# Last phase of the feed-forward product computed bank by bank, with the norm's statistics over three quarters of a row taken beside it

## The chip, the cores and the metric

The kernel runs on all 8 cores of one Trainium2 chip (trn2), the same program on each, without traffic between the cores. The metric is the device time of one execution in microseconds (us), that of the slowest core.

## The reference, cut to what matters

One transformer layer with the norm behind each half, on x of 1 x 8192 x 2048 in fp32. Each core has 1024 tokens.

```python
q, k, v = x @ Wq.T, x @ Wk.T, x @ Wv.T          # reshaped to (B, S, 16 heads, 128)
scores = einsum('bshd,bsgd->bshg', q, k) / sqrt(128)   # heads against heads of one token
out = einsum('bshg,bsgd->bshd', softmax(scores), v)
x = layernorm(x + out @ Wo.T)
result = x @ base_w.T + base_b                  # 2048 x 2048
gate = the two largest of softmax(x @ router_w.T + router_b), scaled to sum 1
lora_out = sum over 8 experts of gate * (x @ lora_A) @ lora_B
x = layernorm(x + result + 2 * lora_out)        # (x - mean) / sqrt(var + 1e-5), over 2048 columns
```

## The kernel before

Five products of 1024 x 2048 by 2048 x 2048 (MQ, MK, MV, MO, MF) follow each other. Each is made with a Strassen-like scheme of seven quadrant products (P1 to P7), each in two column halves, so each of the five has 14 phases (`NPH`), and a phase has 4 steps, s = 0 to 3. A step `t` takes one weight tile of 128 x 1024 and one input tile of the same size. Both are split into a high and a low part in a shorter format: ScalarE casts the high part (`weight_high`, `split_high`), VectorE subtracts it from the source for the low part (`weight_low`, `split_low`), and TensorE makes three matmuls for each product (`unit`). The last residual is folded in the weights, by an identity added on their diagonal. Two weight slots alternate, so `weight_high(w)` waits until the step before the last has been multiplied (semaphore `mm`), and TensorE waits for `w_lo`.

A phase fills four PSUM banks of 512 columns, each for 128 tokens. `unit(m, t, j, first, last)` makes six matmuls into bank j. Four units make a step, so before the change all four banks of a phase are completed in its fourth step. Phases alternate between banks 0 to 3 and 4 to 7. When a phase is done, VectorE adds the banks into accumulators in SBUF (`AC`) in two halves (`evict`). In four of MF's products the gated low-rank part is added with four more matmuls into the same banks (`low_rank_out`), at the end of step 3.

The last phase of all is f = 69 (MF, ph 13, product P3, column half 1). It completes the columns 1536 to 2047 of the last 512 tokens, that is the last quarter of four blocks of 128 rows, which the program calls n = 12 to 15. `rows(n)` is a view of `AC` with 4 x 512 columns. The columns 0 to 1535 of these rows are complete when phase 12 has been evicted.

The norm of a block of rows is made in three parts. `row_sums(n)` on VectorE adds the bias over 2048 columns, with the sum as accumulator output, and makes minus the mean (`NEGMU`). `deviations(n)` on ScalarE takes the square of the row less its mean, with the sum of squares as accumulator output, and then the root. `normalise(n)` on VectorE takes the reciprocal, and scales the row in place. SyncE then stores the block, 1 MB (`store_rows`). Blocks 8 to 11 are done beside phases 12 and 13. For blocks 12 to 15 there are, behind the last phase, four `row_sums`, then four `normalise`, with four `deviations` on ScalarE. A drain stands between an instruction and one that reads its small result on the same engine.

Each engine runs a program of its own in written order: a loop over t, at each t the tables `SUMS_AT`, `s_at`, `sum_at` tell what else is done. SyncE has one queue.

Of the kernel before, what the change touches and what calls it, by code (L numbers as in the profile page):

```python
# [10 lines left out]
ALU = mybir.AluOpType  # L11
# [72 lines left out]
def build_nc():  # L84
# [20 lines left out]
    def prod(f):  # L105
        return ORDER[f // NPH][f % NPH][0]
# [89 lines left out]
    with contextlib.ExitStack() as ctx:  # L196
# [18 lines left out]
        STD = sbuf("STD", 8)  # L215
        RSTD = sbuf("RSTD", 8)
        GS = sbuf("GS", 160)
        PS = ctx.enter_context(nc.psum_tensor("PS", [128, 4096], F32))

        def xq(m, i, j, p=None):  # L220
# [14 lines left out]
              for n, o in enumerate((0, 0, 2048, 0, 0, 2048, 0, 2048))]  # L235
# [12 lines left out]
                  "at_out", "av_mm", "av_out", "bd_zero", "bd_fill", "ln_sum", "ln_std",  # L248
                  "ln_nrm", "lt_mm", "lt_out", "la_ld", "la_diff", "lra_mm", "lra_out",
                  "g_dd", "g_exp", "g_mid", "gt_mm", "gt_out", "lb0_ld", "lb1e_ld", "lb1_ld",  # L250
                  "lb_diff", "bias_ld"]
                 + [f"x11_{p}" for p in range(4)] + [f"raw{k}" for k in range(4)]
                 + [f"traw{k}" for k in range(4)] + [f"xt{n}" for n in range(8)]
                 + [f"pst{z}{q}" for z in range(4) for q in range(2)]
# [47 lines left out]
        def _(sync):  # L302
# [94 lines left out]
            for t in range(NPAIR):  # L397
# [65 lines left out]
                    sync.dma_start(out=BIAS, in_=d_bb[:]).then_inc(S["bias_ld"], 16)  # L463
                if m == MF and ph == 13 and s >= 1:
                    store_rows(8 + s - 1)
            for n in range(11, 16):
                store_rows(n)
            for n in range(8):
                sync.wait_ge(S[f"out{n}"], 16)


        @block.tensor
        def _(pe):
# [76 lines left out]
            def low_rank_out(f):  # L550

                pi, q = prod(f), cols(f)
                mid = MIDT[0] if pi in (P2, P3) else MIDT[1]
                pe.wait_ge(S["gt_out"], 1 if pi in (P2, P3) else 2)
                if pi == P2:
                    pe.wait_ge(S["lb0_ld"], 16)
                    lb = LB_L0
                elif pi == P4:
                    pe.wait_ge(S["lb_diff"], 1)
                    lb = LB_L0  # L560
                else:
                    pe.wait_ge(S["lb1_ld"], 16)
                    lb = LB_L1
                for tb in range(4):
                    inst = pe.matmul(bank(4 * (f % 2) + tb), mid[:, tb * 128:(tb + 1) * 128],  # L565
                                     lb[:, q * 512:(q + 1) * 512], start=False, stop=True)
                return inst

            def beside(m, ph, u):
# [20 lines left out]
            for t in range(NPAIR):  # L590
                f, s = t // 4, t % 4
                m, ph = f // NPH, f % NPH
                if s == 0 and f >= 2:

                    if prod(f - 2) == P1:
                        pe.wait_ge(S["ev_act"], ((f - 2) // NPH) * 2 + cols(f - 2) + 1)
                    else:
                        pe.wait_ge(S["ev_dve"], evicted_dve(f - 2))
                    for kind in OUT:
                        n = out_count(kind, (f - 1) // NPH, (f - 1) % NPH)  # L600
                        if n:
                            pe.wait_ge(S[OUT[kind]], n)
                pe.wait_ge(S["w_lo"], t + 1)
                pe.wait_ge(S["s_lo"], 4 * group_of[f] + s + 1)
                lora = m == MF and prod(f) in (P2, P3, P7, P4)
                for j in range(4):
                    inst = unit(m, t, j, s == 0, s == 3 and not lora)
                    if j < 3:
                        beside(m, ph, s * 4 + j)
                if lora and s == 3:  # L610
                    inst = low_rank_out(f)
                inst.then_inc(S["mm"], 1)
                beside(m, ph, s * 4 + 3)


        @block.scalar
        def _(act):
# [90 lines left out]
            def deviations(n):  # L708
# [8 lines left out]
                act.activation(out=STD[:, c:c + 1], in_=SSQ[:, c:c + 1], func=AF.Sqrt,  # L717
                               scale=1.0 / D, bias=EPSV[:]).then_inc(S["ln_std"], 1)

            def take_features(k, bk):  # L720
                n, j = LT_OF[k]
                act.wait_ge(S["lt_mm"], k + 1)
                if k == 0:

                    act.wait_ge(S["s_lo"], s_group(MO, P7) + 4)
                if k == 8:

                    act.wait_ge(S["s_lo"], s_group(MO, P3) + 4)
                tb, o = n % 4, (8192 if n < 4 else 0) + j * 4096
                act.copy(out=XR[:, o:o + 4096].rearrange(  # L730
                             "p (k t) -> p k t", k=8)[:, :, tb * 128:(tb + 1) * 128],
                         in_=bank(bk, 2).rearrange("p (k t) -> p k t", k=8),
                         ).then_inc(S["lt_out"], 1)
# [19 lines left out]
            for t in range(-1, NPAIR):  # L753
# [29 lines left out]
                    arrange_q(2 * ph + (s + 1) // 2)  # L783
                if m == MF and (ph, s) in ((1, 2), (6, 0)):
                    gate_exponential(0 if ph == 1 else 1)
            for n in range(12, 16):
                deviations(n)


        @block.gpsimd  # L790
# [19 lines left out]
        def _(dve):  # L810
# [139 lines left out]
            def row_sums(n):  # L950
# [5 lines left out]
                else:  # L956
# [8 lines left out]
                dve.tensor_scalar(NEGMU[:, c:c + 1], SUMS[:, c:c + 1], -1.0 / D, None,  # L965
                                  op0=ALU.mult).then_inc(S["ln_sum"], 1)

            def normalise(n):
                c = n % 8
                r = rows(n)  # L970
# [54 lines left out]
                                  op=ALU.mult).then_inc(S["g_mid"], 1)  # L1025

            dve.memset(EPSV[:], EPS).then_inc(S["set_up"], 1)
            for t in range(-2, NPAIR + 2):
                f, s = t // 4, t % 4
                m, ph = f // NPH, f % NPH  # L1030
                if t + 2 < NPAIR:
# [2 lines left out]
                    weight_low(t + 1)  # L1034


                if t >= 4 and s < 2 and prod(f - 1) != P1:
                    if (m, ph) in ((MV, 0), (MV, 11), (MO, 0)):
                        for h in range(2 - 2 * s):
                            evict(f - 1, h)  # L1040
# [25 lines left out]
                if m == MF and (ph, s) == (4, 2):  # L1066
# [1 line left out]
                    dve.wait_ge(S["lb1e_ld"], 16)  # L1068
                    dve.tensor_tensor(LB_L0, LB_L0, LB_L1E,
                                      op=ALU.subtract).then_inc(S["lb_diff"], 1)  # L1070
            for n in range(12, 16):
                row_sums(n)
            for n in range(12, 16):
                normalise(n)

    return nc

# [49 lines left out]
```

## Time and profile before

| | us |
|---|---|
| time, median of 2 runs (lowest, highest) | 1743.35 (1740.4, 1746.3) |
| the profiled execution's own time | 1742.33 |
| its span, first to last instruction, slowest core (core 7) | 1740.8 |
| spans of the eight cores | 1729.8 to 1740.8 |
| mean granted TensorE clock, share of full speed | 0.985 to 0.989 |

The profiled execution takes 1.5 us more than its span; its time lies between the two others. All windows below are of core 7, in us from the start of its span.

### The profile page before, as it was taken

The page shows a single profiled execution, that of the slowest core. Times are in us where ns is not written, and L with a number is a line of the kernel's source. Part 1 is how long each engine was busy: PE and PEld are TensorE (multiplying, and loading weights), DVE is VectorE, ACT ScalarE, POOL GpSimd, SP SyncE. Part 2 cuts the span into 40 slices and gives each one's busy share as a digit, 9 for nine tenths or more (in the row PEclk, how much of TensorE's full clock was granted, in tenths as well). Part 3 has the DMA queues.
Part 4 walks back from the last instruction along what each step waited for, and adds up shares of the span by engine and source line. Part 5 has one row for each costly group of instructions (what it writes and reads, how often), then busy time and mean ns, then how long its engine had stood idle before and what let it go on. Part 6 is the DMA issues. An engine that isn't in the chain of part 4 may idle for free.

```text
span 1740.8 us, 21643 instructions; the slowest of 8 cores (1729.8 to 1740.8 us)
## 1 busy us (share of the span) xinstructions
PE 1670.1 (96%) x7688; PEld 1382.3 (79%) x7688; DVE 1142.5 (66%) x1145; ACT 626.6 (36%) x682; POOL 36.4 (2%) x69
## 2 busy tenths in 40 slices
PE   7999999999999989899999999999999999999993
PEld 5888888888888868788888778888888778877772
DVE  2587666558766646576686363888776337689674
ACT  3333322333332225354433233333345432333242
POOL 0000000000000000000002111000000000000000
PEclk9999999999999999999999999999999999999997
DMA  9565297846529876766246553433545223233423
GB/s 281 156 186 145 72 239 218 230 120 184 147 72 235 247 230 158 205 204 219 97 146 223 164 182 125 154 137 128 195 146 183 97 81 137 85 119 128 165 102 140
DMA packets 104298, 282.07 MB, mean 162 GB/s; under 512 B 8192, under 2 KB 41088, under 8 KB 100864
## 3 DMA queue, kind: packets, MB, share of 16 engines
q1 hardware_dynamic: 104192, 280.68, 52.2%
q8 instruction: 64, 1.05, 0.2%
q14 instruction: 42, 0.34, 0.1%
HBM read 247.09 MB, written 33.55 MB: 161 GB/s over the span
## 4 chain that ended last, share of the span: by engine, by line
PE 87%; DVE 4%; DMA 4%; issue 2%; ACT 1%; DVEq 1%; SPq 0%; POOL 0%; ACTq 0%; POOLq 0%
PE PS L490 80%; DMA MISC<-k_rows 2%; PE PS L508 2%; PE PS L565 2%; PE PS L499 2%; PE PS L537 1%; DVE AC L853 1%; PE PS L521 1%; DMA MISC<-v_rows 1%; DVE SR L920 1%; ACT SR L650 1%; DVE AC L961 1%; DMA XR<-xq 0%; DMA v_rows<-AC 0%; DVE TW L830 0%
## 5 line engine op out<-in xcount | busy, mean ns | idle before, releaser
L490 PE MATMUL PS<-WH,SR 128*128 128x512 f32 x4032 | 939.8, 393 | 5.6 <-DVE SR L920 2.8
L490 PEld LDWEIGHTS PS<-WH,SR 128*128 128x128 f32 x4032 | 755.1, 189 | 166.1 <-issue 11.7
L490 PE MATMUL PS<-SR,WH 128*128 128x512 f32 x2688 | 611.4, 390 | 12.1 <-DVE SR L920 12.1
L490 PEld LDWEIGHTS PS<-SR,WH 128*128 128x128 f32 x2688 | 505.8, 188 | 117.3 <-issue 12.0
L625 ACT CAST WH<-TW 128x1024 fp32r<-128x1024 f32 x160 | 168.9, 1055 | 580.4 <-PE PS L490 550.8
L835 DVE TENSOR_TENSOR WH<-WR,WH 128x1024 fp32r<-128x1024 f32 x120 | 146.9, 1224 | 317.0 <-ACT WH L625 317.0
L835 DVE TENSOR_TENSOR WH<-TW,WH 128x1024 fp32r<-128x1024 f32 x160 | 196.0, 1225 | 225.7 <-ACT WH L625 225.7
L625 ACT CAST WH<-WR 128x1024 fp32r<-128x1024 f32 x120 | 126.5, 1054 | 404.2 <-PE PS L490 386.0
L920 DVE TENSOR_TENSOR SR<-XR,SR 128x1024 fp32r<-128x1024 f32 x200 | 244.1, 1220 | 11.5 <-ACT SR L650 11.4
L650 ACT CAST SR<-XR 128x1024 fp32r<-128x1024 f32 x200 | 209.5, 1048 | 7.2 <-DMA XR<-xq 7.1
L830 DVE TENSOR_TENSOR TW<-WR,TW 128x1024 f32<-128x1024 f32 x160 | 195.4, 1221 | 9.0 <-DMA WR<-wk 2.3
L853 DVE TENSOR_TENSOR AC<-PS,AC 128x1024 f32<-128x1024 f32 x160 | 191.0, 1216 | 12.0 <-PE PS L565 12.0
L499 PE MATMUL PS<-MISC 128*128 128x128 f32 x256 | 34.7, 293 | 13.5 <-DMA MISC<-k_rows 12.9
L499 PEld LDWEIGHTS PS<-MISC 128*128 128x128 f32 x256 | 33.7, 208 | 16.0 <-issue 15.1
L508 PEld LDWEIGHTS PS<-MISC 128*128 128x128 f32 x256 | 32.3, 200 | 8.1 <-issue 7.2
L508 PE MATMUL PS<-MISC 128*128 128x128 f32 x256 | 33.2, 285 | 5.6 <-DMA MISC<-v_rows 4.4
L805 POOL COPY MISC<-AC 32x256 f32<-32x256 f32 x60 | 33.6, 561 | 197.9 <-PE PS L508 196.0
L537 PEld LDWEIGHTS PS<-MISC,XR 128*128 128x128 f32 x256 | 30.8, 190 | 0.6
L537 PE MATMUL PS<-MISC,XR 128*128 128x136 f32 x256 | 30.9, 279 | 0.0
L703 ACT COPY XR<-PS 128x1024 f32<-128x1024 f32 x16 | 16.3, 1016 | 31.8 <-PE PS L508 31.8
L685 ACT COPY AC<-PS 32x256 f32<-32x256 f32 x64 | 23.4, 366 | 11.3 <-PE PS L499 10.6
L899 DVE TENSOR_TENSOR XR<-XR 128x1024 f32<-128x1024 f32 x20 | 24.4, 1218 | 0.0
(72 smaller groups left out, 386.2 us busy)
## 6 DMA issues: line engine op xcount, KB each, us to landing
WR<-wq SPq DMA_DIRECT2D x56, 512.0 KB, 7.5
WR<-wk SPq DMA_DIRECT2D x56, 512.0 KB, 6.9
WR<-wv SPq DMA_DIRECT2D x56, 512.0 KB, 6.3
WR<-wo SPq DMA_DIRECT2D x56, 512.0 KB, 4.1
WR<-bw SPq DMA_DIRECT2D x56, 512.0 KB, 3.4
XR<-xq SPq DMA_DIRECT2D x40, 512.0 KB, 11.7
TW<-wq SPq DMA_DIRECT2D x16, 512.0 KB, 6.5
q_rows<-AC SPq DMA_DIRECT2D x8, 1024.0 KB, 7.3
```

What stands on the lines that cost most here:

```text
L490: inst = pe.matmul(out, stat, mov, start=(first and c == 0 and n == 0), stop=(last and c == 1 and n == 2))
L499: inst = pe.matmul(PS[:, bk * 512 + u * 128:bk * 512 + (u + 1) * 128], QS[:, u * 128:(u + 1) * 128], kv[:, 8 * u:8 * u + 8], start=(u % 4 ...
L508: inst = pe.matmul(PS[:, bk * 512 + u * 128:bk * 512 + (u + 1) * 128], VT[b % 2][:, u * 128:(u + 1) * 128], BD[:, u * 128:(u + 1) * 128], ...
L537: inst = pe.matmul(bank(bk)[:, 0:136], XR[:, o:o + 128], LARW[:, kc * 136:(kc + 1) * 136], start=(kc == 0), stop=(kc == 15))
L565: inst = pe.matmul(bank(4 * (f % 2) + tb), mid[:, tb * 128:(tb + 1) * 128], lb[:, q * 512:(q + 1) * 512], start=False, stop=True)
L625: act.copy(out=wslot(w, 0).bitcast(F32R), in_=w_source(w)).then_inc(S["w_hi"], 1)
L650: act.copy(out=slot(x, 0).bitcast(F32R), in_=s_source(x)).then_inc(S["s_hi"], 1)
L805: inst = pool.tensor_copy(out=b3[r, :, 32 * d:32 * d + 32], in_=a3[r])
L830: inst = dve.tensor_tensor(tsum(w), ring(w), tsum(w), op=ALU.subtract)
L835: dve.tensor_sub(wslot(w, 1).bitcast(F32R), w_source(w), wslot(w, 0).bitcast(F32R)).then_inc(S["w_lo"], 1)
L853: return dve.tensor_tensor(a, ps, b, op=ALU.add)
L920: dve.tensor_sub(slot(x, 1).bitcast(F32R), s_source(x), slot(x, 0).bitcast(F32R)).then_inc(S["s_lo"], 1)
```

## The change

TensorE, last phase: steps 0 and 1 stay as they were. The four matmuls of `low_rank_out` follow step 1 instead of step 3. The eight units of steps 2 and 3 are no longer made step by step but in the order bank 0 and bank 1 of step 2, bank 0 and bank 1 of step 3, then bank 2 and bank 3, each through both steps. A new semaphore, `last_mm`, counts each completed bank. All matmuls remain, in the same number.

VectorE, beside the last phase: `part_sums(n)` for n = 12 to 15 adds the bias and sums over columns 0 to 1535 and makes minus the mean of these. One more instruction adds the bias to the last quarter of all four blocks at once. Behind the phase: the two evictions of 128 x 1024 and the four `row_sums` are gone. For each block `last_sums(n)` adds the bank of 128 x 512 to the last quarter, with its sum, and makes the mean of the whole row and what is to be added to the squares in five instructions of one column; `last_normalise(n)` scales in two halves of 1024 columns. Blocks 12 and 13 go together, then 14, then 15.

ScalarE: `part_squares(n)` squares 1536 columns, beside the phase; `last_deviations(n)` squares the other 512 and takes the root, with bias from `LASTS`.

SyncE: blocks 12 to 15 are stored in halves of 512 KB, eight in place of four of 1 MB.

```diff
+            store_rows(11)
+            for n in range(12, 16):
+                for a in (0, 2):
+                    sync.wait_ge(S["ln_nrm"], 12 + 2 * (n - 12) + a // 2 + 1)
+                    sync.dma_start(out=d_out[first_token(n):first_token(n) + 128,
+                                             a * 512:(a + 2) * 512].rearrange(
+                        "p (a e) -> p a e", a=2), in_=rows(n)[:, a:a + 2, :]
+                        ).then_inc(S[f"out{n - 8}"], 16)
...
+                if f == 5 * NPH - 1 and s >= 2:
+                    continue
...
-                if lora and s == 3:
+                if lora and s == (1 if f == 5 * NPH - 1 else 3):
                     inst = low_rank_out(f)
...
+            for j, t in ((0, NPAIR - 2), (1, NPAIR - 2), (0, NPAIR - 1), (1, NPAIR - 1),
+                         (2, NPAIR - 2), (2, NPAIR - 1), (3, NPAIR - 2), (3, NPAIR - 1)):
+                pe.wait_ge(S["w_lo"], t + 1)
+                inst = unit(MF, t, j, False, t == NPAIR - 1)
+                if t == NPAIR - 1:
+                    inst.then_inc(S["last_mm"], 1)
...
+            def part_squares(n):
+                act.wait_ge(S["part_sum"], n - 11)
+                act.drain()
+                c = n % 8
+                act.activation(out=JUNK[:, 0:1536].rearrange("p (a e) -> p a e", a=3),
+                               in_=rows(n)[:, 0:3, :], func=AF.Square, bias=NEGMU[:, c:c + 1],
+                               accum_out=SSQ[:, c:c + 1]).then_inc(S["ln_std"], 1)
+            def last_deviations(n):
+                c, i = n % 8, n - 12
+                act.wait_ge(S["last_sum"], 2 * i + 1)
+                act.drain()
+                act.activation(out=JUNK[:, 1536:2048], in_=rows(n)[:, 3, :], func=AF.Square,
+                               bias=NEGMU[:, c:c + 1], accum_out=LASTS[:, 4 + i:5 + i])
+                act.drain()
+                act.wait_ge(S["last_sum"], 2 * i + 2)
+                act.activation(out=STD[:, c:c + 1], in_=LASTS[:, 4 + i:5 + i], func=AF.Sqrt,
+                               scale=1.0 / D, bias=LASTS[:, 8 + i:9 + i]
+                               ).then_inc(S["last_dev"], 1)
...
+            def part_sums(n):
+                c = n % 8
+                r = rows(n)[:, 0:3, :]
+                dve.wait_ge(S["ev_dve"], evicted_dve(MF * NPH + 12))
+                dve.scalar_tensor_tensor(r, r, 1.0, BIAS[:, 0:1536].rearrange(
+                    "p (a e) -> p a e", a=3), op0=ALU.mult, op1=ALU.add,
+                    accum_out=SUMS[:, c:c + 1])
+                dve.drain()
+                dve.tensor_scalar(NEGMU[:, c:c + 1], SUMS[:, c:c + 1], -1.0 / 1536, None,
+                                  op0=ALU.mult).then_inc(S["part_sum"], 1)
+            def last_sums(n):
+                c, i = n % 8, n - 12
+                r = rows(n)[:, 3, :]
+                dve.wait_ge(S["last_mm"], i + 1)
+                dve.scalar_tensor_tensor(r, bank(4 + i), 1.0, r, op0=ALU.mult, op1=ALU.add,
+                                         accum_out=LASTS[:, i:i + 1]).then_inc(S["last_sum"], 1)
+                dve.drain()
+                dve.wait_ge(S["ln_std"], n + 1)
+                mu, d, nd = (LASTS[:, k + i:k + i + 1] for k in (12, 16, 20))
+                off = LASTS[:, 8 + i:9 + i]
+                dve.tensor_scalar(mu, SUMS[:, c:c + 1], LASTS[:, i:i + 1], -1.0 / D,
+                                  op0=ALU.add, op1=ALU.mult)
+                dve.tensor_scalar(off, SSQ[:, c:c + 1], 1.0 / D, EPS, op0=ALU.mult,
+                                  op1=ALU.add)
+                dve.drain()
+                dve.tensor_tensor(d, mu, NEGMU[:, c:c + 1], op=ALU.subtract)
+                dve.tensor_tensor(nd, NEGMU[:, c:c + 1], mu, op=ALU.subtract)
+                dve.drain()
+                dve.scalar_tensor_tensor(off, d, nd, off, op0=ALU.mult,
+                                         op1=ALU.add).then_inc(S["last_sum"], 1)
+            def last_normalise(n):
+                c, i = n % 8, n - 12
+                dve.wait_ge(S["last_dev"], i + 1)
+                dve.reciprocal(RSTD[:, c:c + 1], STD[:, c:c + 1])
+                dve.drain()
+                for a in (0, 2):
+                    r = rows(n)[:, a:a + 2, :]
+                    dve.tensor_scalar(r, r, LASTS[:, 12 + i:13 + i], RSTD[:, c:c + 1],
+                                      op0=ALU.add, op1=ALU.mult).then_inc(S["ln_nrm"], 1)
...
+                if (m, ph, s) == (MF, 13, 3):
+                    dve.wait_ge(S["bias_ld"], 16)
+                    u4 = acc(3, 1).rearrange("p (b e) -> p b e", b=4)
+                    dve.wait_ge(S["ev_dve"], evicted_dve(MF * NPH + 11))
+                    dve.tensor_tensor(u4, u4, BIAS[:, 1536:2048].unsqueeze(1)
+                                      .broadcast_to((128, 4, 512)), op=ALU.add)
+                if m == MF and ph == 13 and s >= 1:
+                    for n in {1: (12,), 2: (13, 14), 3: (15,)}[s]:
+                        part_sums(n)
+            for ns in ((12, 13), (14,), (15,)):
+                for n in ns:
+                    last_sums(n)
+                for n in ns:
+                    last_normalise(n)
```

The rows of the order below give the line, the instruction, what it writes and reads, and the semaphores that it waits for. On VectorE, from the last but one weight tile on, there stood before (`WH` is a weight slot, `WR` the loaded weights, `AC` the rows, `XR` the bias):

```order
L835 TENSOR_TENSOR WH<-WR,WH 128x1024 [waits w_hi]
L853 TENSOR_TENSOR AC<-PS,AC 128x1024 [waits mm]
L972 RECIPROCAL RSTD<-STD 128x1 [waits ln_std]
L974 TENSOR_SCALAR AC<-AC,NEGMU,RSTD 128x4x512
L835 TENSOR_TENSOR WH<-WR,WH 128x1024 [waits w_hi]
L853 TENSOR_TENSOR AC<-PS,AC 128x1024 [waits mm] x2
L961 SCALAR_TENSOR_TENSOR AC,SUMS<-AC,XR 128x4x512 [waits bias_ld,ev_dve]
L965 TENSOR_SCALAR NEGMU<-SUMS 128x1
```

and now there stand, at the same place:

```order
L1059 RECIPROCAL RSTD<-STD 128x1 [waits ln_std]
L1061 TENSOR_SCALAR AC<-AC,NEGMU,RSTD 128x4x512
L1016 SCALAR_TENSOR_TENSOR AC,SUMS<-AC,XR 128x3x512 [waits ev_dve]
L1020 TENSOR_SCALAR NEGMU<-SUMS 128x1
L878 TENSOR_TENSOR WH<-WR,WH 128x1024 [waits w_hi]
L1016 SCALAR_TENSOR_TENSOR AC,SUMS<-AC,XR 128x3x512 [waits ev_dve]
L1020 TENSOR_SCALAR NEGMU<-SUMS 128x1
L1016 SCALAR_TENSOR_TENSOR AC,SUMS<-AC,XR 128x3x512 [waits ev_dve]
L1020 TENSOR_SCALAR NEGMU<-SUMS 128x1
L1163 TENSOR_TENSOR AC<-AC,XR 128x2048 [waits bias_ld,ev_dve]
L1016 SCALAR_TENSOR_TENSOR AC,SUMS<-AC,XR 128x3x512 [waits ev_dve]
L1020 TENSOR_SCALAR NEGMU<-SUMS 128x1
```

One partial sum now stands ahead of the last weight tile's low part (L878), and three partial sums and the bias of the last quarters behind it; the evictions are gone. On VectorE the end of the program, from block 14 on, is now (`LASTS` holds the small values):

```order
L1028 SCALAR_TENSOR_TENSOR AC,LASTS<-PS,AC 128x512 [waits last_mm]
L1034 TENSOR_SCALAR LASTS<-SUMS,LASTS 128x1 [waits ln_std]
L1036 TENSOR_SCALAR LASTS<-SSQ 128x1
L1039 TENSOR_TENSOR LASTS<-LASTS,NEGMU 128x1
L1040 TENSOR_TENSOR LASTS<-NEGMU,LASTS 128x1
L1042 SCALAR_TENSOR_TENSOR LASTS<-LASTS 128x1
L1048 RECIPROCAL RSTD<-STD 128x1 [waits last_dev]
L1052 TENSOR_SCALAR AC<-AC,LASTS,RSTD 128x2x512 x2
```

Block 15 repeats these rows; before, all four blocks' sums stood ahead of the first reciprocal. On TensorE the end of the last phase, from step 1's matmuls on, was before (`L565` is the low-rank part):

```order
L490 MATMUL PS<-WH,SR 128x512 [waits w_lo,s_lo]
L490 MATMUL PS<-WH,SR 128x512 x23
L565 MATMUL PS<-XR,MISC 128x512 [waits gt_out,lb1_ld]
L565 MATMUL PS<-XR,MISC 128x512 x3
L196 UNCONDITIONAL_BRANCH
```

where the first two rows, a step of 24 matmuls, came three times (steps 1 to 3). Now it is:

```order
L499 MATMUL PS<-WH,SR 128x512 x23
L574 MATMUL PS<-XR,MISC 128x512 [waits gt_out,lb1_ld]
L574 MATMUL PS<-XR,MISC 128x512 x3
L499 MATMUL PS<-WH,SR 128x512 [waits w_lo,s_lo]
L499 MATMUL PS<-WH,SR 128x512 x5
L499 MATMUL PS<-WH,SR 128x512 [waits w_lo]
```

The low-rank matmuls moved ahead of two steps, and these are in eight units of six, each with a wait of its own.

## Rows read from the trace of the kernel before

**Rows 1.** The page's first line; the chain that ended last, 1690 to 1741 us

```profile
span 1740.8 us, 21643 instructions; the slowest of 8 cores (1729.8 to 1740.8 us)
...
by line: PE PS L490 38.7%; DVE AC L961 18.0%; DVEq L973 7.7%; PE PS L565 6.8%; issue 5.2%; DVE AC L974 3.0%; DVE AC L853 2.5%; DVE NEGMU L965 0.5%; DVE RSTD L972 0.3%; DVEq L960 0.2%; DVEq L964 0.1%; DVEq L865 0.0%; DVEq L958 0.0%
```

**Rows 2.** Timeline of the last 60 us: start us, us, engine, line, operation

```profile
1679.93 0.30 ACT L717 ACTIVATE STD<-SSQ,EPSV 128x1 f32<-128x1 f32 x1
1680.33 0.17 DVE L972 RECIPROCAL RSTD<-STD 128x1 f32<-128x1 f32 x1 [0.32 <-ACT STD L717]
...
1684.24 3.60 PE L565 MATMUL PS<-XR,MISC 128*128 128x512 f32 x8
1687.28 22.38 PE L490 MATMUL PS<-WH,SR 128*128 128x512 f32 x96
1698.24 1.34 DVE L974 TENSOR_SCALAR AC<-AC,NEGMU,RSTD 128x2048 f32<-128x2048 f32 x1
1698.86 1.06 ACT L625 CAST WH<-WR 128x1024 fp32r<-128x1024 f32 x1 [2.01 <-PE PS L490]
1700.02 1.23 DVE L835 TENSOR_TENSOR WH<-WR,WH 128x1024 fp32r<-128x1024 f32 x1 [0.43 <-ACT WH L625]
1709.49 3.60 PE L565 MATMUL PS<-XR,MISC 128*128 128x512 f32 x8
1713.19 2.35 DVE L853 TENSOR_TENSOR AC<-PS,AC 128x1024 f32<-128x1024 f32 x2 [11.95 <-PE PS L565]
1718.38 0.15 DVE L965 TENSOR_SCALAR NEGMU<-SUMS 128x1 f32<-128x1 f32 x1 [0.43 <-issue]
1718.55 2.29 DVE L961 SCALAR_TENSOR_TENSOR AC<-AC,XR 128x2048 f32<-128x2048 f32 x1
1721.11 2.29 DVE L961 SCALAR_TENSOR_TENSOR AC<-AC,XR 128x2048 f32<-128x2048 f32 x1
...
1726.38 1.34 DVE L974 TENSOR_SCALAR AC<-AC,NEGMU,RSTD 128x2048 f32<-128x2048 f32 x1
1727.87 1.35 DVE L974 TENSOR_SCALAR AC<-AC,NEGMU,RSTD 128x2048 f32<-128x2048 f32 x1
...
1730.87 1.34 DVE L974 TENSOR_SCALAR AC<-AC,NEGMU,RSTD 128x2048 f32<-128x2048 f32 x1
```

**Rows 3.** Stretches of the end: us, busy of PE, PEld, DVE, ACT, POOL; clock, DMA share, GB/s

```profile
1728.00:1729.00 1.00, 0.00 (x0) 0.00 (x0) 1.00 (x1) 0.68 (x3) 0.00 (x0) 0.50 0.03 10
1729.00:1730.00 1.00, 0.00 (x0) 0.00 (x0) 0.92 (x3) 0.00 (x0) 0.00 (x0) 0.50 1.01 383
...
1740.00:1740.80 0.80, 0.00 (x0) 0.00 (x0) 0.00 (x0) 0.00 (x0) 0.00 (x0) 0.50 0.04 13
```

**Rows 4.** All eight stores of rows, and the weight loads of MF: us from issue to landing

```profile
DMA to landing us min/median/max: 4.4/4.6/8.2
...
WR<-bw SPq DMA_DIRECT2D x56, 512.0 KB, 3.4
```

**Rows 5.** Groups by shape, 1660 to 1741 us: count, busy us, mean ns of one, idle before

```profile
L961 DVE SCALAR_TENSOR_TENSOR AC<-AC,XR 128x2048 f32<-128x2048 f32 x8 | 18.3, 2288 | 0.2
L713 ACT ACTIVATE XR<-AC,NEGMU 128x2048 f32<-128x2048 f32 x8 | 16.1, 2008 | 20.8 <-DVE NEGMU L965 20.5
L974 DVE TENSOR_SCALAR AC<-AC,NEGMU,RSTD 128x2048 f32<-128x2048 f32 x8 | 10.8, 1346 | 0.6
L965 DVE TENSOR_SCALAR NEGMU<-SUMS 128x1 f32<-128x1 f32 x8 | 1.2, 153 | 1.0 <-issue 0.4
```

**Rows 6.** Timeline of small VectorE instructions in the gates, some with a drain between

```profile
1399.56 0.16 DVE L1015 TENSOR_TENSOR GS<-GS 128x4 f32<-128x4 f32 x1
1399.64 0.18 DVE L1016 TENSOR_TENSOR GS<-GS 128x32 f32<-128x32 f32 x1
1399.90 0.19 DVE L1018 TENSOR_TENSOR GS<-GS 128x32 f32<-128x32 f32 x1
...
1400.43 0.70 DVE L1024 TENSOR_TENSOR MISC<-MISC,GS 128x512 f32<-128x512 f32 x1
```

More of the change, by code:

```diff
@@ L217, in build_nc @@
         GS = sbuf("GS", 160)
+        LASTS = sbuf("LASTS", 24)
         PS = ctx.enter_context(nc.psum_tensor("PS", [128, 4096], F32))
@@ L250, in build_nc @@
                   "g_dd", "g_exp", "g_mid", "gt_mm", "gt_out", "lb0_ld", "lb1e_ld", "lb1_ld",
-                  "lb_diff", "bias_ld"]
+                  "lb_diff", "bias_ld", "last_mm", "part_sum", "last_sum", "last_dev"]
                  + [f"x11_{p}" for p in range(4)] + [f"raw{k}" for k in range(4)]
@@ L465, in _ @@
                     store_rows(8 + s - 1)
-            for n in range(11, 16):
-                store_rows(n)
+            store_rows(11)
[6 more added lines that the diff above has]
+                        ).then_inc(S[f"out{n - 8}"], 16)
             for n in range(8):
-                sync.wait_ge(S[f"out{n}"], 16)
+                sync.wait_ge(S[f"out{n}"], 16 if n < 4 else 32)
         @block.tensor
@@ L565, in low_rank_out @@
                     inst = pe.matmul(bank(4 * (f % 2) + tb), mid[:, tb * 128:(tb + 1) * 128],
-                                     lb[:, q * 512:(q + 1) * 512], start=False, stop=True)
+                                     lb[:, q * 512:(q + 1) * 512], start=False,
+                                     stop=f < 5 * NPH - 1)
                 return inst
@@ L785, in _ @@
                     gate_exponential(0 if ph == 1 else 1)
+                if m == MF and ph == 13 and s >= 2:
+                    for n in range(12 if s == 2 else 13, 13 if s == 2 else 16):
+                        part_squares(n)
             for n in range(12, 16):
-                deviations(n)
+                last_deviations(n)
         @block.gpsimd
@@ L1027, in _ @@
             dve.memset(EPSV[:], EPS).then_inc(S["set_up"], 1)
-            for t in range(-2, NPAIR + 2):
+            for t in range(-2, NPAIR):
                 f, s = t // 4, t % 4
@@ L1034, in _ @@
                     weight_low(t + 1)
-                if t >= 4 and s < 2 and prod(f - 1) != P1:
+                if t >= 4 and s < 2 and prod(f - 1) != P1 and t < NPAIR:
                     if (m, ph) in ((MV, 0), (MV, 11), (MO, 0)):
@@ L1070, in _ @@
                                       op=ALU.subtract).then_inc(S["lb_diff"], 1)
[L1071 to L1074, printed above, removed]
+                if (m, ph, s) == (MF, 13, 3):
[12 more added lines that the diff above has]
+                    last_normalise(n)
     return nc
```

## The prediction

> **What bounds the kernel now.** I read the page's first line, then the chain that ended last, then the timeline from the last phase on, and last the stretches of the DMA. The span is 1740.8 us; in the last 50 us the chain is TensorE's matmuls (L490, L565) and then VectorE's (L961, L973, L974) [rows 1]. The timeline puts times to it: TensorE ends at 1709.49 + 3.60 = 1713.1, VectorE had then been idle for 11.95 us, starts its evictions at 1713.19, and ends with the fourth scaling at 1730.87 + 1.34 = 1732.2 [rows 2]. The DMA engines are silent until 1728.97 (a share of 0.03 in 1728 to 1729), full at 383 GB/s from then on, and done at 1740.03 (0.04 of the last 0.8 us) [rows 3]. So four stores of 1.05 MB take 11.06 us, 1.38 us for each half of one, and the end is set by two things in a row: the moment the first block is scaled (1726.38 + 1.34 = 1727.7), and the drain of the stores behind it. 1.25 us pass from the end of a scaling to its data, 0.75 us from the last data to the end of the span. What lies behind TensorE's end is 27.7 us. The change works on these, and on nothing before 1699.
>
> **TensorE.** No matmul is removed. The low-rank part moves ahead of steps 2 and 3. It costs the stream 1687.28 - 1684.24 = 3.04 us [rows 2] wherever it stands. A step of 24 matmuls is (1709.49 - 1687.28) / 4 = 5.55 us, a unit 1.39 us. Step 1 with its low-rank part now ends 3.04 us later, at 1701.4, and ScalarE's cast of the last weight tile waits for that. It began at 1698.86, 0.47 us behind the step; behind low-rank matmuls I take 0.65 us, as 1713.19 stands to 1709.49 + 3.04. So it starts at 1702.1, and VectorE's low part 1.16 us later as now [rows 2], done at 1704.5. TensorE wants it after two units of step 2, at 1701.4 + 2 x 1.39 = 1704.2, no longer after four. A wait of 0.3 us comes of it; it ends at 1713.4 instead of 1713.1. Bounds are 0 and, if VectorE gets to the low part only behind another partial sum, 2 us. Either costs nothing: the last bank is wanted last, at about 1721, below.
>
> **VectorE beside the last phase.** The row of 2048 columns takes 2.288 us, one of a single column 0.153 us [rows 5], which makes 1.76 us for 1536 columns. Drain, accumulator read and the small mean add 0.27 us: the sums at L961 start 2.56 us apart for 2.29 us of work [rows 2]. A partial sum thus takes 2.03 us. The first starts when block 11 is scaled (1698.24 + 1.34 = 1699.6) and ends at 1701.6, in time for the last low part (1703.25 to 1704.5), so it delays nothing. Two more end at 1708.5, the bias on the four last quarters (2048 columns, 2.29 us) at 1710.8, the fourth partial sum at 1712.9. Banks 0 and 1 are complete near 1706 and 1707 (1701.4 + 0.3, and three and four units), yet **VectorE has no hand free for them before 1712.9**. The order by banks brings nothing; what counts is that 4 x 2.03 + 2.29 = 10.4 us of work move to where VectorE was idle. ScalarE's squares of 1536 columns: (2.008 - 0.30) / 2048 per column on top of 0.30 is 1.58 us, each behind its sum, the last done at 1714.7, and VectorE asks for the first of them at 1713.7, when it has long been there.
>
> **VectorE behind it.** Per block, `last_sums`: 128 x 512 takes 0.70 us, by L1024. Its source here is PSUM, for which the evictions, 2.35 us for two of 1024 as for 2048 columns from SBUF, show no surcharge. Then the accumulator read and five small instructions. Behind a drain the next starts 0.26 us on, without one 0.08 us [rows 6], so 0.09 + 0.08 + 0.26 + 0.08 + 0.26 + 0.19 = 0.96; with the two waits I take 1.70 us. Bounds: 1.4 us without any drain showing, and 2.1 us if the 0.43 us gap that stands before one mean [rows 2] comes in each block. `last_normalise`: a scaling of 2048 columns comes every 1.49 us; 1024 columns are between half of 1.346 (0.67) and, by the line through L965's 0.153, 0.75 us, up to 0.81 if the fixed part is larger. I take 0.75 and 0.2 us for the second instruction: 1.70 us, with the first half ready 1.04 us in.
>
> Blocks 12 and 13 go together: sums until 1712.9 + 2 x 1.70 = 1716.3, scaled at 1718.0 and 1719.7. ScalarE finishes the squares of 15 at 1714.7, then takes 512 columns (0.73 us) and a root of 0.30 us for block 12, done at 1716.0, just ahead. For 14 and 15 nothing covers the way over ScalarE: 1.70 us of sums, then 0.10 us to reach it, the root, 0.10 us back (1680.33 - 1679.93 - 0.30) [rows 2], 0.5 us, then 1.70 us: 3.9 us each. Bounds of the way are 0.3 and 1.0 us, the latter if the squares also come behind the small instructions. VectorE ends at 1719.7 + 2 x 3.9 = **1727.5**, against 1732.2.
>
> **Stores.** The last block's halves are ready at 1726.8 and 1727.5. Data of the first flow from 1726.8 + 1.25 = 1728.05 to 1729.4, of the second to 1730.8, and the span ends 0.75 us on, at **1731.6**. The six earlier halves are issued at 1717.4, 1718.0, 1719.0, 1719.7, 1723.0 and 1723.7 and take 1.38 us each; they are through by 1726.4. The other floor, eight halves back to back behind the first, gives 1717.4 + 1.25 + 11.06 + 0.75 = 1730.5, a microsecond less. SyncE issues in 0.5 us each, and nothing else is queued there.
>
> The sum: 1740.8 - 1731.6 = **9.2 us** less. Against the profiled execution, 1742.33 - 9.2 = 1733.1; against the median of 1743.35, 1734.2. I put 1733.6.
>
> **A rule against the change.** A store of 1 MB takes at least 4.4 us to land and a weight load of half that size 3.4 us [rows 4]: three quarters of the time for half the bytes, when alone. DMA: Bandwidth & Descriptors, section Bandwidth, Measured, of the Trainium skill asks for transfers of 1 MiB or more for three quarters of the peak, and the section on the anatomy of a DMA fits 2.0 us plus bytes by 436 GB/s, an estimate of 3.2 us for a half; eight in single file would be 26 us. By that alone the span would end near 1743, and the change would lose 2 us. The trace speaks against single file: four stores issued 1.5 us apart flowed without a gap at 383 GB/s [rows 3].
>
> **Rivals.**
> *The small steps cost more* (25 in 100). Five one-column instructions for each block, waits between VectorE and ScalarE, and code run for the first time: at the upper bounds 4 x 0.4 + 2 x 0.5 = 2.6 us more, and with half a microsecond for each of two last halves that don't overlap, 3.6 us. It gives 1736 to 1738. For it speaks the 0.43 us gap, against it that this gap stood there once in four.
> *A shorter tail* (10 in 100). Drains hidden, way over ScalarE 0.3 us: 4 x 0.3 + 2 x 0.2 = 1.6 us, but the floor of the stores moves only with the first half, by 0.6 us. It gives 1731.5 to 1732.5.
> *The half stores go in single file, and it ends slower* (4 in 100). Eight stores, each with the 3.4 us of a 512 KB load [rows 4], from 1717.4: 1744.6, which is 3.8 us later than now, 1746 in all. The point from which it decides is (1740.8 - 1717.4) / 8 = 2.9 us for each half.
> *The change doesn't do what it says* (5 in 100): the partial sums don't fit beside the phase, because VectorE reaches them late or TensorE's wait for the last low part grows to several us. Each us of VectorE's lateness is one of the end; two partial sums left outside, 4 us, give 1737.6.
>
> **How the numbers follow.** The forecast (56 in 100) has 1733.6 with about 1.5 us either side from the bounds. The runs of one kernel lie from 1740.4 to 1746.3, so a median may be 2 to 3 us off by itself. The range reaches over the first two rivals and that spread: 1729.5 to 1739.5. The 2% that a measurement can tell from no change is 35 us, more than the whole tail of 27.7 us, so no case reaches it: 1 in 100 each way for something unseen.
>
> **What the profile will show.** Right: VectorE busy nearly without gap from 1699.6 to about 1727.5 (before, idle from 1701.25 to 1713.19); the first L1028 at 1712.9, not at 1706; L1028 to the next block's L1028 1.7 us for 12 to 13, 3.9 us for 14 to 15; a half store's data in 1.4 us; TensorE's end at 1713.4. Wrong would be: the first L1028 near 1707, so that the order of banks counts; gaps of over 1 us before L1048; data of the halves with pauses while several are issued; or a TensorE end beyond 1721, which would put it back on the path.

## The result and the profile after

| | before | changed |
|---|---|---|
| median of all runs (lowest), us | 1741.98 of 17 (1740.1) | 1735.97 of 18 (1731.42) |
| profiled execution, its span | 1742.33, 1740.8 | 1735.62, 1734.1 |
| ratio, 95% interval | | 0.9956 (0.994 to 0.9971) |

The ratio is 7.7 us of 1742, 5 to 10.4 us. The forecast was 9.2 us less, a ratio of 0.9947, and a time of 1733.6; the measured 1735.97 lies in the stated range. A bound of 2% would call it no change; the interval lies wholly below 1. The ratio leaves out the executions in which a die ran at a lower clock; on two of the three other chips on which the experiments ran, even the executions that count are some 1% longer for that reason, so only ratios and tails (which show nothing of it: TensorE's end in them varies by 0.22 us or less over the cores of an execution) are set against the table.

Spans vary by 11 and 14 us over the cores of these two executions, nearly all of it ahead of the last phase. What the change moves is read much closer from **the tail**: from the start of TensorE's low-rank matmuls of phase 12, which the change leaves alone, to the end of the core's span. On core 7 before it starts at 1684.24 [rows 2]. The medians over eight cores, in us from the tail's start:

| | TensorE ends | VectorE ends | span ends |
|---|---|---|---|
| before | 28.85 | 47.97 | 56.65 (56.56 to 56.97) |
| changed | 33.53 | 43.43 | 47.25 (47.21 to 47.92) |

The tail is 9.4 us shorter. On core 7 it is 56.56 - 47.27 = 9.29 us, though the spans differ by 6.7, because this tail starts 2.59 us later (1686.83). So times of the changed kernel below stand 2.6 us late against the prediction's. The timeline of core 7 after, start us, us, engine, line, operation; it answers to [rows 2]:

```profile
1686.83 3.60 PE L574 MATMUL PS<-XR,MISC 128*128 128x512 f32 x8
...
1701.20 3.60 PE L574 MATMUL PS<-XR,MISC 128*128 128x512 f32 x8
1702.09 1.75 DVE L1016 SCALAR_TENSOR_TENSOR AC<-AC,XR 128x1536 f32<-128x1536 f32 x1
...
1704.89 1.04 ACT L644 CAST WH<-WR 128x1024 fp32r<-128x1024 f32 x1 [5.45 <-PE PS L574]
1706.04 1.23 DVE L878 TENSOR_TENSOR WH<-WR,WH 128x1024 fp32r<-128x1024 f32 x1 [1.95 <-ACT WH L644]
1707.62 12.73 PE L499 MATMUL PS<-WH,SR 128*128 128x512 f32 x48 [2.82 <-DVE WH L878]
1709.37 0.15 DVE L1020 TENSOR_SCALAR NEGMU<-SUMS 128x1 f32<-128x1 f32 x1 [0.43 <-issue]
1711.49 2.29 DVE L1163 TENSOR_TENSOR AC<-AC,XR 128x2048 f32<-128x2048 f32 x1
1713.70 1.75 DVE L1016 SCALAR_TENSOR_TENSOR AC<-AC,XR 128x1536 f32<-128x1536 f32 x1
1715.64 0.69 DVE L1028 SCALAR_TENSOR_TENSOR AC<-PS,AC 128x512 f32<-128x512 f32 x1
1717.31 0.69 DVE L1028 SCALAR_TENSOR_TENSOR AC<-PS,AC 128x512 f32<-128x512 f32 x1
1719.20 1.53 DVE L1052 TENSOR_SCALAR AC<-AC,LASTS,RSTD 128x1024 f32<-128x1024 f32 x2
1722.34 0.68 DVE L1028 SCALAR_TENSOR_TENSOR AC<-PS,AC 128x512 f32<-128x512 f32 x1
1724.57 0.16 DVE L1048 RECIPROCAL RSTD<-STD 128x1 f32<-128x1 f32 x1 [0.49 <-ACT STD L756]
1726.27 0.68 DVE L1028 SCALAR_TENSOR_TENSOR AC<-PS,AC 128x512 f32<-128x512 f32 x1
1728.74 1.53 DVE L1052 TENSOR_SCALAR AC<-AC,LASTS,RSTD 128x1024 f32<-128x1024 f32 x2
```

The reader is to see VectorE busy from 1702.09 until the first bank is taken (L1028) at 1715.64, but for 1.95 us ahead of the last low part (L878) and 0.43 us ahead of one mean (L1020), then 1.67 us to the next block and 3.93 us from block 14 to 15. TensorE's row of 48 matmuls carries a wait of 2.82 us. The stretches of the same core; columns as in [rows 3]:

```profile
1710.00:1711.00 1.00, 1.00 (x4) 0.81 (x3) 1.00 (x1) 1.00 (x1) 0.00 (x0) 0.50 0.04 8
1711.00:1712.00 1.00, 1.00 (x5) 0.81 (x5) 0.90 (x4) 0.73 (x3) 0.00 (x0) 1.00 0.00 0
...
1721.00:1722.00 1.00, 0.00 (x0) 0.00 (x0) 1.00 (x2) 0.00 (x0) 0.00 (x0) 1.00 1.00 367
...
1728.00:1729.00 1.00, 0.00 (x0) 0.00 (x0) 0.43 (x3) 0.30 (x1) 0.00 (x0) 0.50 1.03 387
1729.00:1730.00 1.00, 0.00 (x0) 0.00 (x0) 1.00 (x2) 0.00 (x0) 0.00 (x0) 0.50 0.38 137
1730.00:1731.00 1.00, 0.00 (x0) 0.00 (x0) 0.27 (x1) 0.00 (x0) 0.00 (x0) 0.50 0.49 188
1731.00:1732.00 1.00, 0.00 (x0) 0.00 (x0) 0.00 (x0) 0.00 (x0) 0.00 (x0) 0.50 1.02 375
```

The half stores of this core flow at 352 to 387 GB/s side by side, with one gap of 1.1 us in 1729 to 1731: the DMA waits for block 15 and is no longer the bound by itself. Behind TensorE's wait its granted clock is at the half level (1.2 GHz) until 1711, at the full one (2.4 GHz) from then on. The view of the waits of VectorE, 1700 to 1734 us (who waited, for whom, us in all, times, longest):

```profile
DVE WH L878 <- ACT WH L644: 2.0, 1, 2.0
DVE RSTD L1048 <- ACT STD L756: 1.0, 2, 0.5
DVE LASTS L1034 <- issue: 0.7, 4, 0.2
DVE NEGMU L1020 <- issue: 0.4, 1, 0.4
```

### The profile page after: what moved, and what is told of

It is laid out like the page before. It is cut to its first block, busy times and chain, and to the rows that moved or that the text cites. A ratio compares the mean times of both kernels' runs of the same rounds, so it can differ in the third digit from the quotient of the medians.

```text
span 1734.1 us, 21730 instructions; the slowest of 8 cores (1720.4 to 1734.1 us)
## 1 busy us (share of the span) xinstructions
PE 1674.2 (97%) x7688; PEld 1385.6 (80%) x7688; DVE 1146.5 (66%) x1176; ACT 628.0 (36%) x690; POOL 37.8 (2%) x69
## 4 chain that ended last, share of the span: by engine, by line
PE 87%; DVE 4%; DMA 3%; DVEq 2%; issue 2%; ACT 1%; SPq 0%; POOL 0%; ACTq 0%; POOLq 0%
PE PS L499 80%; DMA MISC<-k_rows 2%; PE PS L574 2%; PE PS L517 2%; PE PS L508 2%; PE PS L546 1%; DVE AC L896 1%; PE PS L530 1%; DVE SR L963 1%; ACT SR L669 1%; DMA MISC<-v_rows 1%; DMA XR<-xq 0%; DVE TW L873 0%; DVE XR L957 0%; DVEq L1019 0%
## 5 line engine op out<-in xcount | busy, mean ns | idle before, releaser
L878 DVE TENSOR_TENSOR WH<-WR,WH 128x1024 fp32r<-128x1024 f32 x120 | 146.9, 1224 | 318.7 <-ACT WH L644 318.7
L878 DVE TENSOR_TENSOR WH<-TW,WH 128x1024 fp32r<-128x1024 f32 x160 | 196.1, 1225 | 232.6 <-ACT WH L644 232.6
```

What stands on the lines that cost most here:

```text
L878: dve.tensor_sub(wslot(w, 1).bitcast(F32R), w_source(w), wslot(w, 0).bitcast(F32R)).then_inc(S["w_lo"], 1)
```

## The experiments

All numbers are in us from the tail's start, medians over the eight cores of one profiled execution. VectorE's end varies by 0.05 us or less over the cores of an execution, the span's end by 0.15 to 2 us. Where a ratio of times is not given below, the run has too few executions for one, and only its tail is read; step_order is a single execution.

| run | TensorE ends | VectorE ends | span ends | expected |
|---|---|---|---|---|
| half_stores_alone | 28.85 | 48.73 | 56.02 | 56.1 |
| whole_stores | 33.50 | 43.43 | 48.25 | 48.1 |
| waits_at_units | 29.13 | 43.44 | 47.66 | 47.25 |
| step_order | 28.89 | 43.43 | 48.03 | 47.3 to 47.7 |
| bank_order_alone | 29.13 | 42.39 | 51.16 | 50 |
| interleaved | 33.50 | 42.26 | 47.30 | 46.2 |
| bias_early | 29.25 | 39.93 | 45.17 | 44.1 |
| two_whole_blocks | 29.13 | 38.95 | 45.05 | 42.6 |
| changed_again | 33.49 | 43.43 | 47.56 | 47.2 |
| two_whole_again | 29.12 | 38.96 | 45.06 | 45 |

**Half stores in the kernel before.**

```diff
-                dve.tensor_scalar(r, r, NEGMU[:, c:c + 1], ...).then_inc(S["ln_nrm"], 1)
+                    for a in (0, 2):
+                        dve.tensor_scalar(r[:, a:a + 2, :], ...).then_inc(S["ln_nrm"], 1)
```

> The kernel before, with only this: blocks 12 to 15 are scaled in two halves of 1024 columns and stored in eight halves of 512 KB. The tail is counted from the start of the low-rank matmuls of phase 12 on TensorE to the end of the core's span, median of the eight cores: 56.65 us in the kernel before, 47.25 us in the changed one. Theory (stores overlap, the end is the first store plus 11.06 us of data): the first half is ready about 0.5 us earlier, tail 56.1 us. Rival (half stores go in single file, 3.4 us each): tail about 70 us.

The tail is 0.6 us shorter at 56.02 (on the cores 55.79 to 57.33), and VectorE 0.76 us later. Single file, the slower rival, is ruled out: it wanted 70.

**Whole stores in the changed kernel.**

```diff
-                for a in (0, 2):
-                    sync.wait_ge(S["ln_nrm"], 12 + 2 * (n - 12) + a // 2 + 1)
+                sync.wait_ge(S["ln_nrm"], 12 + 2 * (n - 12) + 2)
```

> The changed kernel, but each of blocks 12 to 15 is stored at once, 1 MB, when both its halves are scaled. Theory: only the last block counts, whose data take 2.77 us behind the last scaling instead of what is left of two halves of 1.38 us; tail 0.7 to 0.9 us longer than the changed kernel's 47.25 us, 48.1 us. Rival (halves are a cost, since each carries its own fixed time): tail shorter than 47.25 us.

48.25: the halves bring 1.0 us by the median of the cores. It is what the last block alone explains: 43.43 + 1.25 + 2.77 + 0.75 = 48.2.

**TensorE's waits at the units.**

```diff
+                if f == 5 * NPH - 1 and s >= 2:
+                    continue
                 pe.wait_ge(S["w_lo"], t + 1)
                 pe.wait_ge(S["s_lo"], 4 * group_of[f] + s + 1)
                 lora = m == MF and prod(f) in (P2, P3, P7, P4)
-                if f == 5 * NPH - 1 and s >= 2:
-                    continue
...
                 pe.wait_ge(S["w_lo"], t + 1)
+                pe.wait_ge(S["s_lo"], 4 * group_of[5 * NPH - 1] + t % 4 + 1)
                 inst = unit(MF, t, j, False, t == NPAIR - 1)
```

> The changed kernel, but TensorE's waits for the two last weight tiles stand at the units alone. In the changed one they also stand ahead of the skip in the loop, so TensorE idles 2.82 us for the last low part before the first of the eight units, and its granted clock falls to half until 1711 us. Theory: it ends about 4 us earlier, 29.4 us after the tail's start instead of 33.5, VectorE's last instruction stays at 43.4 us and the tail at 47.25 us, since VectorE comes to the banks late anyway. Rival (the stall is on the path): the tail is 2 to 4 us shorter.

TensorE ends 4.4 us earlier, and VectorE's end moves by 0.01 us. The timeline of core 1 of this run, columns as above, shows no wait ahead of the 48 matmuls:

```profile
1714.96 3.60 PE L574 MATMUL PS<-XR,MISC 128*128 128x512 f32 x8
1718.00 11.73 PE L499 MATMUL PS<-WH,SR 128*128 128x512 f32 x48
...
1719.81 1.23 DVE L879 TENSOR_TENSOR WH<-WR,WH 128x1024 fp32r<-128x1024 f32 x1 [1.96 <-ACT WH L645]
```

and this stretch its clock at the full level:

```profile
1721.00:1723.00 2.00, 2.00 (x10) 1.44 (x9) 1.71 (x3) 0.46 (x2) 0.00 (x0) 1.00 0.00 0
```

The stall is off the path. The span's end is spread over 47.21 to 48.27, its lowest as in the changed kernel.

**Step order.** TensorE's waits stand as in waits_at_units, so its end is early here too.

```diff
-            for j, t in ((0, NPAIR - 2), (1, NPAIR - 2), (0, NPAIR - 1), ...):
+            for j, t in [(j, t) for t in (NPAIR - 2, NPAIR - 1) for j in range(4)]:
```

> As the run with the waits at the units, but the eight units stand step by step again (four banks of step 2, then four of step 3), so all banks are completed in TensorE's last 5.6 us. All partial sums stay. Theory: VectorE asks for the first bank 28.8 us after the tail's start; bank 0 is then complete since 25.3 or so, bank 3 since 29.5, long before it is wanted. VectorE's last instruction stays at 43.4 us, tail 47.3 to 47.7 us. Rival (the order by banks carries part of the gain): tail longer by 1 us or more.

VectorE ends at 43.43 again. The span's end, 47.25 to 49.04 over the cores, misses the 47.3 to 47.7 by the median; it is 0.4 us above the run before by the median, which is less than its spread, and its lowest is that of the changed kernel. With the partial sums in place and TensorE not stalled, the order by banks brings nothing to VectorE.

**Bank order without partial sums.** It leaves TensorE as in waits_at_units.

```diff
+            for n in range(12, 16):
+                r = rows(n)[:, 3, :]
+                dve.wait_ge(S["last_mm"], n - 11)
+                dve.tensor_tensor(r, bank(4 + n - 12), r, op=ALU.add)
+                dve.drain()
+                row_sums(n)
+            for n in range(12, 16):
+                normalise(n)
```

> TensorE as in the run with the waits at the units; the rest as before the change: no partial sums or squares, for each block as its bank is complete one add of 128 x 512 and the sums over 2048 columns, then four whole scalings and four stores of 1 MB. Theory: the order by banks and the partial sums replace each other. Without partial sums VectorE is idle when the first bank is complete; sums start about 21.5 us after the tail's start instead of 29, four times 3.3 us, first scaling about 6.5 us earlier, tail about 50 us. Rival (the order by banks gives nothing in itself): tail 56.6 us.

5.5 us of the 9.4 come without any partial sum and with whole stores, 1.2 us fewer than I worked out. The timeline of core 1 (tail from 1678.66) shows why: the first bank is taken at 22.4 us, not 21.5, and a block takes 3.4 us (the first 3.7), not 3.3:

```profile
1701.08 0.69 DVE L1153 TENSOR_TENSOR AC<-PS,AC 128x512 f32<-128x512 f32 x1 [1.98 <-PE PS L493]
1701.98 2.29 DVE L996 SCALAR_TENSOR_TENSOR AC<-AC,XR 128x2048 f32<-128x2048 f32 x1 [0.21 <-issue]
...
1708.20 0.69 DVE L1153 TENSOR_TENSOR AC<-PS,AC 128x512 f32<-128x512 f32 x1
...
1711.58 0.69 DVE L1153 TENSOR_TENSOR AC<-PS,AC 128x512 f32<-128x512 f32 x1
...
1715.20 1.35 DVE L1053 TENSOR_SCALAR AC<-AC,NEGMU,RSTD 128x2048 f32<-128x2048 f32 x1
```

Set beside step_order, which has the partial sums without the order (VectorE's end at 43.43, tail 48.03), it shows that the two compete for the same idle stretch of VectorE: either brings over half of the tail's gain, and the order adds nothing to VectorE's end once the partial sums are there. VectorE even ends a microsecond sooner here than in the changed kernel; the span's end is later because the first store starts so late, with 4.2 MB behind it.

**Interleaved end.**

```diff
-            for ns in ((12, 13), (14,), (15,)):
-                for n in ns:
-                    last_sums(n)
-                for n in ns:
-                    last_normalise(n)
+            last_sums(12)
+            for n in (13, 14, 15):
+                last_sums(n)
+                last_normalise(n - 1)
+            last_normalise(15)
```

> The changed kernel, but behind the last phase VectorE does the last sums of block n + 1 ahead of the scaling of block n, for all blocks, so the way over ScalarE lies beside other work each time. Theory: VectorE waits 0.5 us less for each of blocks 14 and 15 and ends at 42.4 us after the tail's start instead of 43.4; then the stores' own floor (first half plus 13.1 us) comes as late as the last half, tail 46.2 us. Rival (the small instructions, not the way over ScalarE, are the cost): no change.

VectorE gains 1.17 us, as expected, and the tail nothing (lowest core 47.15). The timeline of the scalings on core 1 (span 1725.8):

```profile
1714.35 1.53 DVE L1052 TENSOR_SCALAR AC<-AC,LASTS,RSTD 128x1024 f32<-128x1024 f32 x2
...
1717.69 1.53 DVE L1052 TENSOR_SCALAR AC<-AC,LASTS,RSTD 128x1024 f32<-128x1024 f32 x2
...
1719.37 1.53 DVE L1052 TENSOR_SCALAR AC<-AC,LASTS,RSTD 128x1024 f32<-128x1024 f32 x2
```

Blocks 14 and 15 now come 1.7 us apart, but their data take 4 x 1.38 = 5.5 us. From the first half of 14, ready near 1718.5: 1718.5 + 1.25 + 5.5 + 0.75 = 1726.0. My floor in the expectation looked only at the very first and the last half. Core 7 (span 1747.1) gives the same sum, and shows the pause in the DMA that it needs: block 14's scaling starts at 1738.96, so its data flow from about 1741.0, where the DMA share of 1740 to 1741 is 0.42, and 1741.0 + 5.5 + 0.75 = 1747.3. On core 1 there was no such pause, as its stores had been slowed before. Two stretches of core 1:

```profile
1714.00:1715.00 1.00, 0.00 (x0) 0.00 (x0) 0.92 (x3) 0.40 (x3) 0.00 (x0) 1.00 1.11 221
...
1724.00:1725.00 1.00, 0.00 (x0) 0.00 (x0) 0.00 (x0) 0.00 (x0) 0.00 (x0) 0.50 0.98 369
```

At a full share the DMA moved only 221 GB/s in one of them; the last section comes back to it.

**Bias early.** Waits at the units, blocks taken in turns.

```diff
+                if (m, ph, s) == (MF, 13, 1):
+                    part_sums(12)
+                    u4 = ...     # bias on the four last quarters
+                if (m, ph, s) == (MF, 13, 2):
+                    part_sums(13)
+            last_sums(12); part_sums(14); last_sums(13); last_normalise(12)
+            part_sums(15); last_sums(14); last_normalise(13)
+            last_sums(15); last_normalise(14); last_normalise(15)
```

The diff is cut to VectorE and in part put in short; ScalarE's squares stand in the same turns.

> Waits at the units; VectorE adds the bias of the last quarters in its idle stretch ahead of the last low part instead of behind two partial sums (2.29 us where 1.95 us were idle), and takes block 12's last sums up ahead of the partial sums of 14, and so on in turns. Theory: the first scaled half is ready about 4 us earlier, VectorE ends 3.1 us earlier, at 40.3 us; tail 44.1 us. TensorE gets the last low part 0.35 us later, which costs nothing. Rival (a later low part or ScalarE's turn become the bound): tail over 45.5 us.

VectorE ends 3.5 us earlier than in the changed kernel, the span 2.1 us. Again the last two blocks come together and their data queue: on core 6 (span 1783.1) their scalings start at 1774.83 and 1776.52, and from the first half of block 14, at about 1775.6, 1.25 + 5.5 + 0.75 us lead to 1783.1.

**Two whole blocks.** Blocks 13 and 14 by an add and sums over 2048 columns, and stored whole; 12 and 15 by parts, stored in halves.

```diff
+            last_sums(12)
+            whole_sums(13)
+            last_normalise(12)
+            whole_sums(14)
+            normalise(13)
+            last_sums(15)
+            normalise(14)
+            last_normalise(15)
```

> Waits at the units; blocks 12 and 15 by partial sums, their bias in VectorE's idle stretch; blocks 13 and 14 by one add of the complete bank and sums over 2048 columns, which is 4.9 us of VectorE for a block against 5.9 us by parts, and costs nothing extra where the bank is complete in time; blocks 13 and 14 are scaled and stored whole. Theory: VectorE has 18.4 us behind the last low part, ends at about 38.8 us after the tail's start, tail 42.6 us, 4.6 us less than the changed kernel. Rival (the squares of 2048 columns of block 14 and the root of block 15 queue on ScalarE): tail 44 to 45 us.

VectorE's end is met (38.95 for 38.8), the tail is not (45.05 for 42.6): DMA sits idle, then three blocks queue. The rival's number, 44 to 45, came nearer, but not by its cause: a queue on ScalarE would have made VectorE late. The repetition, beside the changed kernel on one chip:

> The changed kernel itself, beside the kernel before on the same chip. Tail 47.2 us against 56.65 us; ratio 0.9946 if the tail's 9.4 us are all that the change moves, with an interval that holds it. Rival (something outside the tail gives part of it back, as the first measured ratio of 0.9956 could mean): the start of the tail lies later than in the kernel before by more than its spread over cores.

> The run with two whole blocks once more, beside the changed kernel on the same chip. Tail 45 us, ratio to the kernel before 0.9933 (11.6 us), 2.2 us less than the changed kernel. Rival (the stores' drain takes back what VectorE gains, as in the interleaved run): the same time as the changed kernel.

The timeline of core 1 of the repetition (span 1723.1):

```profile
1706.01 1.53 DVE L1054 TENSOR_SCALAR AC<-AC,LASTS,RSTD 128x1024 f32<-128x1024 f32 x2
...
1711.08 1.35 DVE L1063 TENSOR_SCALAR AC<-AC,NEGMU,RSTD 128x2048 f32<-128x2048 f32 x1
1714.23 1.35 DVE L1063 TENSOR_SCALAR AC<-AC,NEGMU,RSTD 128x2048 f32<-128x2048 f32 x1
1715.72 1.54 DVE L1054 TENSOR_SCALAR AC<-AC,LASTS,RSTD 128x1024 f32<-128x1024 f32 x2
```

Block 13 is ready at 1712.43; 1.25 + 3 x 2.77 + 0.75 later is 1722.7, against 1723.1. The stretch ahead of it:

```profile
1710.00:1713.00 3.00, 0.00 (x0) 0.00 (x0) 2.85 (x7) 2.02 (x2) 0.00 (x0) 0.55 0.28 91
```

shows DMA at 0.28 there. By time, two_whole_blocks was 0.9917 (0.9839 to 0.9996) of the kernel before in the first of the two measurements and 0.9952 (0.9878 to 1.0026) in the second, where the changed kernel had 0.9947 (0.9894 to 1.0001). The tails put it 2.2 and 2.5 us ahead of the changed kernel by the medians, and no core is an exception; the times do not separate the two. The interleaved run had 0.9925 (0.9847 to 1.0004). Nor do they show anything given back outside the tail: in changed_again it starts at 1670.9 to 1680.4 us on cores 0 to 3, in the kernel before at 1673.1 to 1680.0.

## Why the forecast held, step by step

- **Where VectorE stands when the banks are complete.** Forecast 1712.9, with the later start 1715.5; measured 1715.64. The 10.4 us of work moved to its idle stretch took 3 x 1.75 + 1.76 and 2.29 us plus the small steps. The 0.43 us gap came once, behind the second partial sum, and cost the end about 0.3 us at most.
- **The end on VectorE.** 1.67 us for `last_sums` (1.70 forecast), 3.93 from block 14 to 15 (3.9), end at 43.43 us of the tail; 1727.5 was 1727.5 - 1684.24 = 43.3.
- **The stores.** Ready plus 1.25, two halves of 1.38, plus 0.75: forecast 1731.6, with 2.6 us 1734.2, measured 1734.1. whole_stores sizes the halves at 1.0 us; half_stores_alone shows that they overlap. The prediction's "through by 1726.4" for the six earlier halves leaves out that the fifth has to wait for the four ahead of it: its own numbers give 1727.0, without an effect on the end. The rule of the Trainium skill (DMA: Bandwidth & Descriptors, section Bandwidth, Measured) that asks for 1 MiB or more, measured there on loads issued from GpSimd, does not decide for these stores from SyncE, which follow each other closely: a half lands in 3.5 us by the median, yet on core 7 eight of them flow at 352 to 387 GB/s. What the halves cost on other cores stands in the last section.
- **The step that missed: TensorE's wait for the last low part.** The prediction said that "TensorE wants it after two units of step 2, at 1701.4 + 2 x 1.39 = 1704.2, no longer after four", and priced the wait at 0.3 us with an upper bound of 2. It was 2.82 us in the profile's row (3.4 us from where waits_at_units starts its next matmul: 20.79 for 17.40 us of the tail), above the bound, and then 12.73 us for the 48 matmuls where 11.73 suffice without it; 3.4 + 1.0 are the 4.4 us. The loop makes both steps' waits before it reaches `continue`, so TensorE has to have step 3's low part before the first unit of step 2. The order of the program shows only one merged wait there, which I did not read as two. TensorE ended 4.7 us later than before, not 0.3. That a later TensorE costs nothing as long as it ends ahead of the last bank's turn was forecast, and waits_at_units shows it: 4.4 us of TensorE given back, VectorE's end unmoved, because bank 3 is taken only at 1726.27, 6 us after TensorE's end. The prediction put that turn at "about 1721", though its own sums say 1719.7 + 3.9 = 1723.6; so there was more room than it said.
- **"The order by banks brings nothing."** True with the partial sums and TensorE's end at 28.9 us of the tail (step_order), not in general: without them it brings 5.5 us. The partial sums had already filled the stretch in which it could have worked. Nor is it quite true of the changed kernel with its late TensorE. Made step by step, bank 0 would be complete three units before TensorE's end at 33.5, near 29.1 to 29.4 us by an estimate from 48 matmuls in 11.73 us and 24 in 5.55, while VectorE asks for it at 28.8: the order by banks may save up to half a microsecond there. No run has that combination.
- **The rivals.** The single file is refuted. The small steps cost as forecast. Of the rival in which the change doesn't fit beside the phase, one condition came in part, TensorE's longer wait; the partial sums did fit, and nothing was lost by it. The shorter tail came in none of the runs that keep the changed kernel's order. What the experiments' own expectations overlooked, the queue of the stores, is not in the prediction's list; it binds only once VectorE is faster.

The measured ratio's middle gives 7.7 us, the tail 9.4. Both fit in the interval, and the 0.9947 of changed_again is 9.3 us of 1760, in a wide interval; the difference is left to the scatter of the runs. The interval reaches from 5 to 10.4 us, a factor of two, so it is the tail that confirms the single steps, not the time.

## What to carry to other kernels

When work moves into an idle stretch of an engine, work out when that engine is free again before giving a price to data that come earlier: two ideas that feed on one idle stretch don't add up. For a tail that ends in stores, the end is the largest, over all of them, of (ready + latency + everything still to be moved), not only that of the first or last; spread the blocks' completions as far apart as their data take. A transfer cut in two can be faster on one core and slower beside a neighbour that does the same, so look at the cores one by one. Where the spread between cores hides an effect, time from an instruction just ahead of the change.

## What was not expected of the hardware

Engine ends are far more regular than the times: VectorE's last instruction came within 0.05 us of the same distance from the tail's start on all cores of an execution, while spans differed by 7 us and more. One stall of 2.82 us of TensorE, in a stream that was dense before, was followed by a granted clock of half speed for some 3 us, until 1711; in waits_at_units, without the stall, it stayed at the full level.

The slow stretch of the interleaved run is no single case. In the last 20 us or so of all cores of the twelve profiled executions there are 867 stretches of 1 us with a DMA share above 0.98. Of these 737 moved 346 to 416 GB/s, and 130 only 205 to 344. The slow ones come on two neighbouring cores (0 and 1, 2 and 3, and so on) together: in the interleaved run, while core 1 moved 221, 332, 236 and 338 GB/s in the four stretches from 1714 to 1718, core 0 moved 242, 268, 223 and 324. In 124 of the 130 the neighbour's stores were under way, by times counted from each core's own start. All 130 lie in the nine executions with half stores. In the other three (before, whole_stores, bank_order_alone) both cores of a pair stored at full share in 56 stretches, and none was slow; in the seven that store all four blocks by halves 62 of 101 such stretches were. So half stores seem to have a price that the prediction did not have: beside a neighbour that also stores, they are often slowed. It shows in the scatter of the span's end: 48.18 to 48.33 us of the tail over the cores of whole_stores, but 47.21 to 47.92 for the changed kernel and 47.22 to 48.60 for its repetition, so on the slowest core the gain of the halves may be lost. The mechanism stays open, and no run was made to isolate it.
